# A fused decoder block on one core: the rotary projections of the cross-attention moved to the end of a step and into two banks of the transposed scores, and the users of one shared PSUM bank put in another order

## The chip, the cores and the metric

The kernel runs on one core of a Trainium2 chip. The metric is the device time of one execution in microseconds (us). The kernel before took 308.36 us (median of three runs, 308.3 to 308.81).

## The reference, cut to what matters

Three sublayers follow one another on `x` of 16 x 64 x 256 (1024 tokens of 256 features): a gated scan with ternary weights, a cross-attention with rotary embedding, and a gated feed-forward net in fp8. The change lies in the attention alone:

```python
q = proj(Wq, bq, layernorm(x));  k = proj(Wk, bk, ctx);  v = proj(Wv, bv, ctx)   # 16 x (64 x 256)
q = rope(q, 4);  k = rope(k, 4)              # 8 heads of 8 channels, rotary on 4 of them
scores = einsum('bhqd,bhkd->bhqk', q, k) / sqrt(8)
p = softmax(scores, axis=-1)                  # over 256 keys
out = einsum('bhqk,bhkd->bhqd', p, v)
x = x + proj(Wo, bo, out)
```

## The kernel before, in words

**Tiles and steps.** A sample is a 64 x 256 matrix, and two samples fill a tile of 128 partitions (`NT` = 8 tiles). The attention is a pipeline of eight steps, one for each tile `j`. Every engine has its own `step(i, c)` with j = 2i + c, unrolled for j = 0, 5, 6 and 7, and a hardware loop over the pairs (1, 2) and (3, 4). The order of the work on each engine is written out by hand, and engines wait on one another's semaphores. Engines work their queues in order: a wait holds everything behind it.

**What step j does.** Scores are computed twice. The *scores* of tile j+1 (`score`, L1631), queries on partitions, go to banks 0 and 1 in turn, and VectorE takes the row maxima (`maxima`, L1198, one reduction of 128 x 512 for each bank, 16 in a step). The maxima go back through TensorE and ScalarE into the query stack. The *turned* scores of tile j (`turned`, L1652), keys on partitions and maxima already subtracted, go to banks 2 to 5: q = 1 takes banks 4 and 5, q = 0 takes banks 2 and 3. ScalarE takes their exponential (`exps`, L792). TensorE multiplies with the values (`weigh`, L1669, bank 6). Below, **c0 to c7** are the eight calls of `turned` in a step (u = 0 to 3, q = 1 then 0); each also issues one pair of scores of tile j+1, which VectorE reads as reduction pair **D0 to D7** (`more(u, pair)`).

**Bank 7 is serial.** On TensorE nine short pieces of a step use bank 7 in turn, and each waits until the reader of the one before is done (`take`). In order: `values` after c0, `maxima(i, c, 1)` after c1, `project_qk(1)` of tile j+3 after c2, `divide(j-1, 1)` after c3, `back(j-1)` after c4, `maxima(i, c+1, 0)` after c5, `output(j-1)` after c6, `project_qk(0)` of tile j+3 and `divide(j, 0)` after c7. Between two calls of `turned` there is always a `weigh`.

**The rotary chain of a tile.** VectorE normalises the tile (`stats`, `moments`, `normalise`; GpSimd computes the power between). `project_qk(qk)` (L1509) writes the product and its swapped copy; VectorE multiplies with the rotary table (`cossin`, L1103); GpSimd adds twice (`rotate`, L490 and L492); ScalarE rounds to fp16 (`high`, L684); GpSimd subtracts (`low`, L502); SyncE copies the result into the stacks (`keys`, `queries`), which the scores of tile j+3 read in step j+2. In the prologue, `project_qk` of tile 2 runs between the first scores, and those of tiles 0 and 1 use banks 4 and 5 already.

**Tail.** `variances(*FSPAN[0])` on VectorE takes the statistics of tiles 0 to 5 for the feed-forward net at the start of step 7.

Of the kernel before, what the change touches and what calls it, by code (L numbers as in the profile page):

```python
# [23 lines left out]
NT = TOK // P  # L24
# [44 lines left out]
def decoder(nc, x, ctx, w_in, w_dt, w_x, w_out, chan, norm_w, att_qk, att_w, att_b, rope, ident, w_gate, w_lin, out):  # L69
# [4 lines left out]
    with ExitStack() as es:  # L74
# [7 lines left out]
        ps = es.enter_context(nc.psum_tensor("ps", [P, 8, 512], F32))  # L82
# [195 lines left out]
        e_ok = sem("e_ok")  # L278
# [272 lines left out]
        def _(act):  # L551
# [124 lines left out]
            def high(qk, i, c):  # L676
                j, slot = 2 * i + c, c % 2
                act.wait_ge(qk_add[qk], 2 * j + 2)
                if not (isinstance(j, int) and j < 2):
                    k = i + c // 2  # L680
                    for b in range(2):
                        act.wait_ge(st_in[slot][b], 16 * 4 * k)
                        act.wait_ge(k_in[slot][b], 16 * 3 * k)
                act.activation(qkp[slot][:, 0, qk], rot[qk], ACT.Copy).then_inc(qk_hi[qk], 1)  # L684
# [103 lines left out]
            def exps(j, u, q):  # L788
                act.wait_ge(t_full, 8 * j + 2 * u + (1 - q) + 1)
                if not (isinstance(j, int) and j < 1):  # L790
                    act.wait_ge(pv_ok, 4 * j + u - 3)
                act.activation(pt[2 * u + q], ps[:, 2 + 2 * q:4 + 2 * q, :], ACT.Exp).then_inc(e_ok, 1)  # L792
# [7 lines left out]
            def back(j):  # L800
                act.wait_ge(at_full, j + 1)
                if not (isinstance(j, int) and j < 1):
                    act.wait_ge(wo_full, j)
                act.activation(attT, ps[:, 7, 0:D], ACT.Copy).then_inc(at_read, 1)
# [6 lines left out]
            def step(i, c, last=9):  # L811
                j = 2 * i + c
                first = isinstance(j, int) and j == 0
                exps(j, 0, 1)
                if last > 2:
                    high(0, i, c + 2)
                values(i, c)
                exps(j, 0, 0)
                if not first:
                    weighted(j - 1, 1)  # L820
                maxima(i, c, 1)
                exps(j, 1, 1)
                exps(j, 1, 0)
                exps(j, 2, 1)
                if not first:
                    back(j - 1)
                exps(j, 2, 0)
                weighted(j, 0)
                if last > 1:
                    maxima(i, c + 1, 0)  # L830
                exps(j, 3, 1)
                if last > 3:
                    high(1, i, c + 3)
                exps(j, 3, 0)

            step(0, 0)
            with act.Fori(0, 2) as i:
# [51 lines left out]
        def _(dve):  # L889
# [208 lines left out]
            def cossin(qk, j):  # L1098
                dve.wait_ge(qk_full[qk], j + 1)
                if not (isinstance(j, int) and j < 1):  # L1100
                    dve.wait_ge(qk_add[qk], 2 * j)
                bank = 4 + qk if isinstance(j, int) and j < 2 else 7
                dve.tensor_tensor(tqk[qk], ps[:, bank, :].rearrange("p (a t) -> p a t", a=2), ropet[:],  # L1103
                                  ALU.mult).then_inc(qk_read[qk], 1)

            norm(0)
# [125 lines left out]
            def variances(a, b):  # L1232

                dve.wait_ge(x2_ok, b + 1)
                for j in range(a, b):
                    dve.bn_stats(fst[:, j], R[:, j]).then_inc(f_st, 1)
                dve.wait_ge(f_st, b)
                for j in range(a, b):
                    dve.bn_aggr(fmv[:, j], fst[:, j]).then_inc(f_ag, 1)
                dve.wait_ge(f_ag, b)  # L1240
                dve.tensor_scalar(fve[:, a:b], fmv[:, a:b, 1], EPS, None, ALU.add).then_inc(f_ve, 1)

            def step(i, c, last=9):

                j = 2 * i + c
                first = isinstance(j, int) and j == 0

                def more(u, pair):
                    if last > 1:
                        maxima(j + 1, u, pair)  # L1250

                if last == 1:
                    variances(*FSPAN[0])
                if last > 3:
                    stats(j + 3)
                    dve.wait_ge(n_st, j + 4)
                more(0, 0)
                if last > 3:
                    moments(j + 3)
                more(0, 1)  # L1260
                if last > 3:
                    normalise(j + 3)
                more(1, 0)
                if last > 3:
                    cossin(1, j + 3)
                more(1, 1)
                if not first:
                    divide(j - 1, 1)
                more(2, 0)
                more(2, 1)  # L1270
                more(3, 0)
                if not first:
                    residual(j - 1)
                more(3, 1)
                if last > 3:
                    cossin(0, j + 3)
                divide(j, 0)
# [61 lines left out]
        def _(pe):  # L1339
# [154 lines left out]

            def project_qk(qk, i, c):
                j, slot = 2 * i + c, c % 2
                first = isinstance(j, int) and j < 2
                if not first:
                    take(qk_read[qk], j + 1)
                elif j == 0:  # L1500
                    pe.wait_ge(bcl_ok, NT)
                else:
                    pe.wait_ge(qk_read[qk], j)
                bank = 4 + qk if first else 7
                pe.wait_ge(x1n_ok, j + 1)
                pe.wait_ge(ctxt_in[slot], 16 * (i + c // 2 + 1))
                for r in range(2):
                    for k, src in enumerate((x1n, ctxt[slot])):
                        last = pe.matmul(ps[64 * k:64 * k + 64, bank, r * D:(r + 1) * D], attqk[:, k, qk, r], src,  # L1509
                                         start=True, stop=True)  # L1510
                last.then_inc(qk_full[qk], 1)
# [128 lines left out]
            def turned(i, c, u, q, beside):  # L1640

                j, slot, b, hg = 2 * i + c, c % 2, u // 2, u % 2
                n = 2 * u + 1 - q
                if hg == 0 and q == 1:
                    pe.wait_ge(m_in[slot][b], 16 * (i + c // 2 + 1))
                if not (isinstance(j, int) and 8 * j + n < 2):
                    pe.wait_ge(e_ok, 8 * j + n - 1)
                first = score(i, c + 1, u, 2 * (1 - q)) if beside else iter(())
                for k in range(2):
                    for g in (2 * q, 2 * q + 1):  # L1650
                        head = slice(32 * g, 32 * g + 32)
                        last = pe.matmul(ps[:, 2 + g, k * D:(k + 1) * D], kst[slot][head, b, hg, k * P:(k + 1) * P],  # L1652
                                         qst[slot][head, b, hg, :], start=True, stop=True)
                    scored = next(first, None)
                last.then_inc(t_full, 1)
                if beside:
                    scored.then_inc(s_full, 1)
                    scores(i, c + 1, u, 1 - q, (1,))
# [63 lines left out]
            def step(i, c, last=9):  # L1722
                j = 2 * i + c
                first = isinstance(j, int) and j == 0
                for u in range(4):
                    before = (i, c, u - 1) if u else (i, c - 1, 3)
                    turned(i, c, u, 1, last > 1)
                    if u or not first:
                        weigh(*before, 0)
                    if u == 0:  # L1730
                        values(i, c)
                    if u == 1 and last > 3:
                        project_qk(1, i, c + 3)
                    if u == 2 and not first:
                        back(j - 1)
                    if u == 3 and not first:
                        output(j - 1)
                    turned(i, c, u, 0, last > 1)
                    if u or not first:
                        weigh(*before, 1)  # L1740
                    if u == 0:
                        maxima(i, c, 1)
                    if u == 1 and not first:
                        divide(j - 1, 1)
                    if u == 2 and last > 1:
                        maxima(i, c + 1, 0)
                    if u == 3 and last > 3:
                        project_qk(0, i, c + 3)
                divide(j, 0)

            for qk in range(2):
                pe.wait_ge(qk_read[qk], 2)
            step(0, 0)
            with pe.Fori(0, 2) as i:
                bank7[0] = (nm_read, 4 * i + 1)
# [144 lines left out]
```

## Time and profile before

| | |
|---|---|
| median of three runs | 308.36 us |
| profiled execution, device time | 311.31 us |
| profiled execution, first to last instruction (span) | 309.4 us |
| mean granted TensorE clock | 0.916 |
| TensorE matmul / weight load busy | 237.0 / 127.0 us |
| VectorE busy | 242.4 us |
| ScalarE busy | 193.2 us |
| GpSimd busy | 92.3 us |
| attention pipeline (step 0 begins, step 7 ends) | about 157 to 277 us |

Busy time is summed over instructions of one execution. Matmuls overlap in the array and their ends are modelled, so a busy TensorE is not one at its peak. "Idle" beside a row is the time in which the engine stood still before it, and the arrow names what ended that.

### The profile page before, as it was taken

The page shows a single profiled execution, that of the slowest core. Times are in us where ns is not written, and L with a number is a line of the kernel's source. Part 1 is how long each engine was busy: PE and PEld are TensorE (multiplying, and loading weights), DVE is VectorE, ACT ScalarE, POOL GpSimd, SP SyncE. Part 2 cuts the span into 40 slices and gives each one's busy share as a digit, 9 for nine tenths or more (in the row PEclk, how much of TensorE's full clock was granted, in tenths as well). Part 3 has the DMA queues.
Part 4 walks back from the last instruction along what each step waited for, and adds up shares of the span by engine and source line. Part 5 has one row for each costly group of instructions (what it writes and reads, how often), then busy time and mean ns, then how long its engine had stood idle before and what let it go on. Part 6 is the DMA issues. An engine that isn't in the chain of part 4 may idle for free. (4 is left out here: it accounts for less than half of the span.)

```text
span 309.4 us, 6208 instructions
## 1 busy us (share of the span) xinstructions
PE 237.0 (77%) x2090; PEld 127.0 (41%) x2090; DVE 242.4 (78%) x486; ACT 193.2 (62%) x291; POOL 92.3 (30%) x140
## 2 busy tenths in 40 slices
PE   0196188894868938735889898989898999987994
PEld 0152145443536524421333333333333443436994
DVE  4859977988698999968777787879787888735653
ACT  2559045557898979370155676767676878883562
POOL 6963993000050003435231423323231800101000
PEclk9999759997697999967558999999999999999999
DMA  7950000056005000011101111111111110000111
GB/s 229 387 174 1 0 1 2 1 179 228 0 3 188 0 0 2 17 38 38 48 2 40 50 45 46 41 31 51 31 48 33 38 41 26 3 0 2 36 51 53
DMA packets 14895, 17.06 MB, mean 55 GB/s; under 512 B 2568, under 2 KB 12824, under 8 KB 14872
## 3 DMA queue, kind: packets, MB, share of 16 engines
q1 hardware_dynamic: 14872, 16.75, 16.7%
q8 instruction: 14, 0.23, 0.3%
q14 instruction: 9, 0.07, 0.1%
HBM read 10.30 MB, written 1.05 MB: 37 GB/s over the span
## 5 line engine op out<-in xcount | busy, mean ns | idle before, releaser
L1198 DVE TENSOR_REDUCE mx<-ps 128x2 f16<-128x512 f32 x128 | 81.7, 686 | 5.6 <-PE ps L1631 3.4
L1631 PE MATMUL ps<-xpp 32*128 32x256 f16 x256 | 42.9, 293 | 7.9 <-DVE mx L1198 6.9
L792 ACT ACTIVATE xc<-ps 128x1024 f32<-128x1024 f32 x32 | 32.2, 1015 | 24.0 <-PE ps L1652 23.8
L1383 PE MATMUL ps<-W,xq 128*128 128x512 bf16 x96 | 25.7, 414 | 2.3 <-DVE W L952 1.4
L1652 PE MATMUL ps<-xpp 32*128 32x256 f16 x256 | 27.0, 281 | 0.0
L490 POOL TENSOR_TENSOR taps<-taps 128x256 f32<-128x256 f32 x16 | 11.6, 726 | 41.4 <-DVE taps L1103 41.4
L1631 PEld LDWEIGHTS ps<-xpp 32*128 32x128 f16 x256 | 12.2, 94 | 23.4 <-DVE mx L1198 20.9
L1669 PE MATMUL ps<-xc,dtt 128*32 128x256 f32 x256 | 21.0, 399 | 0.8 <-ACT cc L798 0.6
L502 POOL TENSOR_TENSOR xpp<-taps,xpp 128x256 f16<-128x256 f32 x16 | 11.6, 728 | 32.7 <-ACT xpp L684 32.7
L1509 PE MATMUL ps<-xmw,attqk 128*64 128x256 f32 x64 | 19.7, 439 | 1.7 <-DVE xmw L1096 1.7
L1509 PE MATMUL ps<-taps,attqk 128*64 128x256 f32 x64 | 19.7, 439 | 0.0
L792 ACT ACTIVATE pp<-ps 128x1024 f32<-128x1024 f32 x16 | 16.4, 1023 | 5.3 <-PE ps L1652 5.3
L1103 DVE TENSOR_TENSOR taps<-ps,ropet 128x512 f32<-128x512 f32 x16 | 10.9, 689 | 8.7 <-PE ps L1509 8.1
L792 ACT ACTIVATE al<-ps 128x1024 f32<-128x1024 f32 x16 | 16.2, 1010 | 1.8 <-PE ps L1652 1.4
L1315 DVE TENSOR_TENSOR uu<-ps,uu 128x1024 fp8e4<-128x1024 f32 x8 | 9.8, 1225 | 9.3 <-ACT uu L862 6.5
L1781 PE MATMUL ps<-bb,w8g 128*128 128x128 fp8e4 x256 | 15.8, 219 | 0.0
L1383 PEld LDWEIGHTS ps<-W,xq 128*128 128x128 bf16 x96 | 9.5, 105 | 14.5 <-issue 2.5
L461 POOL TENSOR_TENSOR nrs<-nve,nhalf 128x1 f32<-128x1 f32 x8 | 4.8, 603 | 34.5 <-DVE nve L1089 34.5
L1781 PEld LDWEIGHTS ps<-bb,w8g 128*128 128x128 fp8e4 x256 | 15.1, 98 | 0.1
L1377 PE MATMUL ps<-identf,xt 128*128 128x128 f32 x32 | 6.4, 353 | 11.1 <-ACT xt L604 11.1
L1470 PE MATMUL ps<-xpp,taps 128*128 128x512 f32 x32 | 14.5, 594 | 0.0
L1345 PE MATMUL ps<-asum,ones 128*128 128x1 f32 x8 | 1.8, 291 | 16.1 <-ACT W L563 16.1
(176 smaller groups left out, 568.8 us busy)
## 6 DMA issues: line engine op xcount, KB each, us to landing
xpp<-xpp SPq DMA_DIRECT2D x96, 32.0 KB, 1.9
W<-w_x SPq DMA_DIRECT2D x1, 2048.0 KB, 12.5
W<-w_gate SPq DMA_DIRECT2D x1, 2048.0 KB, 7.5
X<-x_in SPq DMA_DIRECT2D x2, 512.0 KB, 4.7
W<-w_dt SPq DMA_DIRECT2D x1, 1024.0 KB, 8.0
W<-w_lin SPq DMA_DIRECT2D x1, 1024.0 KB, 10.0
X<-ctx_in SPq DMA_DIRECT2D x1, 1024.0 KB, 5.6
taps<-X SPq DMA_DIRECT2D x8, 128.0 KB, 2.0
```

The lines of the kernel that those rows point to most:

```text
L490: pool.tensor_tensor(rot[qk], tqk[qk][:, 0], tqk[qk][:, 1], ALU.add).then_inc(qk_add[qk], 1)
L502: pool.tensor_tensor(qkp[slot][:, 1, qk], rot[qk], qkp[slot][:, 0, qk], ALU.subtract).then_inc(qk_lo[qk], 1)
L792: act.activation(pt[2 * u + q], ps[:, 2 + 2 * q:4 + 2 * q, :], ACT.Exp).then_inc(e_ok, 1)
L1103: dve.tensor_tensor(tqk[qk], ps[:, bank, :].rearrange("p (a t) -> p a t", a=2), ropet[:], ALU.mult).then_inc(qk_read[qk], 1)
L1198: dve.tensor_reduce(mx[b][:, hg, :, 2 * pair + e], ps[:, e, :].rearrange("p (q k) -> p q k", q=2), AX, ALU.max, negate=True).then_inc(s_re ...
L1383: last = pe.matmul(ps[:, bank + i, :], xq[:, g // 2, k, t * P:(t + 1) * P], w3(first, k, n, slice(c0, c0 + INNER)), start=k == 0, stop=k = ...
L1470: last = pe.matmul(ps[:, CONV[h] + ct % 2, :], taps[:, ct, k], xpp[:, h, ct, :, k:k + T], start=k == 0, stop=k == 3)
L1509: last = pe.matmul(ps[64 * k:64 * k + 64, bank, r * D:(r + 1) * D], attqk[:, k, qk, r], src, start=True, stop=True)
L1631: yield pe.matmul(ps[:, g % 2, q * D:(q + 1) * D], qst[slot][head, b, hg, q * P:(q + 1) * P], kst[slot][head, b, hg, :], start=True, stop= ...
L1652: last = pe.matmul(ps[:, 2 + g, k * D:(k + 1) * D], kst[slot][head, b, hg, k * P:(k + 1) * P], qst[slot][head, b, hg, :], start=True, stop ...
L1669: last = pe.matmul(ps[32 * g:32 * g + 32, 6, hg * D:(hg + 1) * D], vst[slot][:, b, k, GRP * hg + g, :], pt[2 * u + g // 2][:, g % 2, k * D ...
L1781: last = pe.matmul(ps[:, bank + t // 4, (t % 4) * P:(t % 4 + 1) * P], w8g[:, side, k, t * P:(t + 1) * P], x3T[c % 2][:, k], start=k == 0, ...
```

## The change

Nothing is computed otherwise. (1) `project_qk` always writes bank 4 (queries) or bank 5 (keys). Both calls of a step stand after c7 and its `weigh`, keys first. (2) In place of the turn at bank 7 they wait for the exponentials of c6 (`e_ok` of 8(j-3)+7), and c0 of the next step waits until VectorE has read both (`qk_read` of j+3); the single wait ahead of step 0 goes. (3) The other seven users of bank 7 keep their cyclic order, but `divide(j-1, 1)` now follows c2 and `back(j-1)` follows c3. (4) VectorE: both `cossin` stand at the end of the step, `normalise` after D6, `moments` after D1, `divide(j-1, 1)` between D2 and D3, and in step 7 `variances` follows `divide(6, 1)`. (5) ScalarE: `high(0)` moves behind the exponentials of c3, `back` ahead of those of c4, `high(1)` to the very end of the step.

```diff
@@ scalar, step @@
                 exps(j, 0, 1)
-                if last > 2:
-                    high(0, i, c + 2)
                 values(i, c)
...
                 exps(j, 1, 0)
-                exps(j, 2, 1)
+                if last > 2:
+                    high(0, i, c + 2)
                 if not first:
                     back(j - 1)
+                exps(j, 2, 1)
                 exps(j, 2, 0)
                 weighted(j, 0)
                 if last > 1:
                     maxima(i, c + 1, 0)
                 exps(j, 3, 1)
+                exps(j, 3, 0)
                 if last > 3:
                     high(1, i, c + 3)
-                exps(j, 3, 0)
@@ vector, cossin @@
-                bank = 4 + qk if isinstance(j, int) and j < 2 else 7
-                dve.tensor_tensor(tqk[qk], ps[:, bank, :].rearrange("p (a t) -> p a t", a=2), ropet[:],
+                dve.tensor_tensor(tqk[qk], ps[:, 4 + qk, :].rearrange("p (a t) -> p a t", a=2), ropet[:],
@@ vector, step @@
-                if last == 1:
-                    variances(*FSPAN[0])
                 if last > 3:
                     stats(j + 3)
                     dve.wait_ge(n_st, j + 4)
                 more(0, 0)
+                more(0, 1)
                 if last > 3:
                     moments(j + 3)
-                more(0, 1)
-                if last > 3:
-                    normalise(j + 3)
                 more(1, 0)
-                if last > 3:
-                    cossin(1, j + 3)
-                more(1, 1)
                 if not first:
                     divide(j - 1, 1)
+                more(1, 1)
+                if last == 1:
+                    variances(*FSPAN[0])
                 more(2, 0)
                 more(2, 1)
                 more(3, 0)
+                if last > 3:
+                    normalise(j + 3)
                 if not first:
                     residual(j - 1)
                 more(3, 1)
+                if last > 3:
+                    cossin(1, j + 3)
                 if last > 3:
                     cossin(0, j + 3)
                 divide(j, 0)
@@ tensor, project_qk @@
-                first = isinstance(j, int) and j < 2
-                if not first:
-                    take(qk_read[qk], j + 1)
-                elif j == 0:
+                if isinstance(j, int) and j < 1:
                     pe.wait_ge(bcl_ok, NT)
                 else:
                     pe.wait_ge(qk_read[qk], j)
-                bank = 4 + qk if first else 7
+                if not (isinstance(j, int) and j < 3):
+                    pe.wait_ge(e_ok, 8 * (j - 3) + 7)
+                bank = 4 + qk
@@ tensor, turned @@
+                if u == 0 and q == 1 and not (isinstance(j, int) and j > NT - 3):
+                    for qk in range(2):
+                        pe.wait_ge(qk_read[qk], j + 3)
@@ tensor, step: the loop over u is written out @@
+                turned(i, c, 0, 1, last > 1)
+                if not first:
+                    weigh(i, c - 1, 3, 0)
+                values(i, c)
+                turned(i, c, 0, 0, last > 1)
+                if not first:
+                    weigh(i, c - 1, 3, 1)
+                maxima(i, c, 1)
+                turned(i, c, 1, 1, last > 1)
+                weigh(i, c, 0, 0)
+                if not first:
+                    divide(j - 1, 1)
+                turned(i, c, 1, 0, last > 1)
+                weigh(i, c, 0, 1)
+                if not first:
+                    back(j - 1)
+                turned(i, c, 2, 1, last > 1)
+                weigh(i, c, 1, 0)
+                turned(i, c, 2, 0, last > 1)
+                weigh(i, c, 1, 1)
+                if last > 1:
+                    maxima(i, c + 1, 0)
+                turned(i, c, 3, 1, last > 1)
+                weigh(i, c, 2, 0)
+                if not first:
+                    output(j - 1)
+                turned(i, c, 3, 0, last > 1)
+                weigh(i, c, 2, 1)
+                if last > 3:
+                    project_qk(1, i, c + 3)
+                if last > 3:
+                    project_qk(0, i, c + 3)
                 divide(j, 0)
 
-            for qk in range(2):
-                pe.wait_ge(qk_read[qk], 2)
             step(0, 0)
```

## Rows read from the trace of the kernel before

**Rows 1.** Stages: step 0, step 3, step 5; window, length, busy by engine, clock.

```profile
157.00:174.00 17.00, 15.74 (x147) 6.20 (x147) 12.54 (x23) 10.40 (x15) 4.83 (x8) 0.76 0.10 28
...
206.80:223.30 16.50, 15.09 (x175) 6.38 (x174) 13.74 (x28) 11.45 (x17) 4.88 (x8) 1.00 0.14 41
...
239.70:252.80 13.10, 12.25 (x158) 5.35 (x150) 11.30 (x21) 10.84 (x16) 6.79 (x5) 1.00 0.13 37
```

**Rows 2.** Timeline of VectorE in step 3: start, length, what, idle before it.

```profile
206.76 0.26 DVE L1205 RECIPROCAL rec<-ps 128x16 f32<-128x16 f32 x1 [0.75 <-PE ps L1693]
...
208.15 1.29 DVE L1198 TENSOR_REDUCE mx<-ps 128x2 f16<-128x512 f32 x2 [0.25 <-DVE nst L1084]
...
209.66 1.29 DVE L1198 TENSOR_REDUCE mx<-ps 128x2 f16<-128x512 f32 x2
210.87 0.41 DVE L1096 TENSOR_SCALAR xmw<-R,nmv,nrs 128x256 f32 x1
...
213.13 0.69 DVE L1103 TENSOR_TENSOR taps<-ps,ropet 128x512 f32<-128x512 f32 x1 [0.66 <-PE ps L1509]
...
218.32 1.29 DVE L1198 TENSOR_REDUCE mx<-ps 128x2 f16<-128x512 f32 x2 [0.23 <-PE ps L1631]
220.01 0.48 DVE L1217 SCALAR_TENSOR_TENSOR R<-ps,bo,R 128x256 f32 x1 [0.40 <-PE ps L1707]
...
223.28 0.26 DVE L1205 RECIPROCAL rec<-ps 128x16 f32<-128x16 f32 x1 [0.75 <-PE ps L1693]
```

**Rows 3.** Timeline of TensorE in the same step.

```profile
207.93 0.71 PE L1616 MATMUL ps<-attw,xmw 128*128 128x128 f32 x4
...
209.82 0.64 PE L1669 MATMUL ps<-al,dtt 128*32 128x256 f32 x8
210.27 0.39 PE L1683 MATMUL ps<-identh,mx 128*4 128x128 f16 x4
...
211.91 0.43 PE L1509 MATMUL ps<-xmw,attqk 128*64 128x256 f32 x1
...
212.92 0.28 PE L1652 MATMUL ps<-xpp 32*128 32x256 f16 x2
...
213.26 0.64 PE L1669 MATMUL ps<-xc,dtt 128*32 128x256 f32 x8
213.95 0.65 PE L1693 MATMUL ps<-identf,cc 128*128 128x128 f32 x4
214.54 0.28 PE L1652 MATMUL ps<-xpp 32*128 32x256 f16 x2
...
217.85 0.28 PE L1652 MATMUL ps<-xpp 32*128 32x256 f16 x2
...
219.16 0.70 PE L1707 MATMUL ps<-cc,attw 128*128 128x256 f32 x2
```

**Rows 4.** Timeline of ScalarE in the same step.

```profile
210.60 0.60 ACT L798 ACTIVATE cc<-ps 128x512 f32<-128x512 f32 x1 [0.35 <-PE ps L1669]
211.10 0.57 ACT L786 ACTIVATE xpp<-ps 4x512 f16<-4x512 f16 x1
```

**Rows 5.** Timeline of GpSimd in the same step.

```profile
213.90 0.73 POOL L490 TENSOR_TENSOR taps<-taps 128x256 f32<-128x256 f32 x1 [2.92 <-DVE taps L1103]
```

**Rows 6.** SyncE's issues in the same step.

```profile
213.35 1.75 SPq L339 DMA_DIRECT2D xpp<-xpp  x3
...
217.06 0.53 SPq L347 DMA_DIRECT2D xpp<-xpp  x1
```

**Rows 7.** DMA issues on the page: count, KB each, median us to landing.

```profile
xpp<-xpp SPq DMA_DIRECT2D x96, 32.0 KB, 1.9
```

**Rows 8.** Timeline of TensorE in the prologue's end and in step 0.

```profile
156.56 0.59 PE L1719 MATMUL ps<-attb,attw 128*128 128x1 f32 x2 [0.79 <-DVE taps L1103]
...
162.37 0.69 PE L1509 MATMUL ps<-xmw,attqk 128*64 128x256 f32 x1
...
164.28 0.39 PE L1652 MATMUL ps<-xpp 32*128 32x256 f16 x2
```

More of the change, by code:

```diff
@@ L1724, in step @@
                 first = isinstance(j, int) and j == 0
[L1725 to L1748, printed above, removed]
+                turned(i, c, 0, 1, last > 1)
```

## The prediction

> **What bounds the kernel now.** I read the page's busy shares first, then the busy time by stage, then the timelines of each engine through one step. The shares say only that TensorE and VectorE are both near 77% of the span. The stages say more: the five steps that project (0 to 4) take about 16.5 us each, step 5, which doesn't, 13.1 [rows 1]. In a projecting step VectorE is busy 13.74 of 16.5 us, ScalarE 11.45, GpSimd 4.88. So VectorE is nearest to the bound, yet it stands still for almost 3 us, and that idle time is all there is to win.
>
> The timelines show why it stands still. VectorE has only the two score banks as a store: one reduction pair. While TensorE does something long, VectorE drains the pair in 1.2 us (209.66 to 210.87, rows 2) and waits. In the step shown it waits 0.66 us ahead of the first rotary product, 0.75 us ahead of the reciprocal at the end, 0.40 ahead of the residual, 0.25 behind the statistics [rows 2], with a few of 0.1 to 0.25 more. The 0.75 is a serial chain on bank 7: TensorE may not start `divide(j, 0)` until VectorE has read the projection ahead of it in the same bank.
>
> **Rules for a step, from rows.** I write the new order out as a schedule. All prices are start to start, at full clock.
> - TensorE: a call of `turned` with its scores 0.34 when nothing blocks it, and a projection 1.01 (211.91, 212.92, 213.26, rows 3). The other pieces take 0.07 less than their row's length (`divide` 213.95 to 214.54 with 0.65): `divide` 0.59, `weigh` 0.57 (0.45 ahead of fp16 transposes), `values` 0.64, `maxima` 0.32, `output` 0.63 [rows 3]; `back`, with half the transposes of `divide`, 0.37 by estimate.
> - VectorE: a pair 1.21, moments 0.30, normalise 0.32, rotary product 0.61 (its 0.69 less the overlap of 0.08 that pairs show), reciprocal and product 0.49, residual 0.40, statistics with their own wait 0.66 [rows 2].
> - Links: D can begin 0.47 after its call of `turned` began (217.85 to 218.32, rows 2, 3). The next call can't end before VectorE has read the pair: D0 at 208.15, next `weigh` at 209.82, so D + 1.67 [rows 2, 3]. A projection's start to its rotary product is 1.22 (211.91 to 213.13), `divide` to reciprocal 0.70, output to residual 0.85 (219.16 to 220.01) [rows 2, 3]. The end of c1 to the weighted copy on ScalarE is 0.78 (209.82 to 210.60), and that copy with the next one 1.07 [rows 3, 4].
>
> As a test I ran the old order through these rules: 16.3 us for a step, where the reciprocals at the ends of two steps lie 16.52 apart (206.76 and 223.28, rows 2). The rules run 0.1 to 0.2 short in a step.
>
> **The new order, time 0 at the start of c7.** `weigh` to 0.97. The wait for the exponentials of c6 costs nothing: they were given 1.5 us earlier. Keys 0.97 to 1.98, queries to 2.99, `divide(j, 0)` to 3.6: bank 7 is long free. VectorE ends D7 at 1.82, multiplies the keys at 2.19 and the queries at 3.20, the reciprocal at 3.81. Its wait of 0.75 is gone, for the division no longer stands behind a read of the same bank. The new wait of c0 ends at 3.95, 0.35 after `divide`: it is a cost, and everything on TensorE is queued behind it, but VectorE is busy until the statistics end at 4.9 anyway, and its first scores are ready at 4.42. D0 4.97, c1 ends 6.7, D1 6.25. `moments` behind D1, c2 starts at 7.47, D2 7.94. `divide(j-1, 1)` needs the copy of the maxima out of bank 7: c1's end at 6.7 plus 0.78 plus 1.07 gives 8.6, while its `weigh` ends at 8.48: a stall of 0.14. Reciprocal 9.31, D3 9.80, D4 11.04 (`back` fits ahead of c4), D5 12.50, D6 13.93, c6 ends 14.2, `output`, normalise hides at 15.1 ahead of the residual at 15.58, D7 15.98, and c7 at 15.36. A period of **15.36, with what the rules run short 15.5**, against 16.5. So VectorE's idle time falls by one microsecond: the hole of a projection in mid-step (0.66) and the serial chain at the end (0.75) go, and about 0.4 of new waits comes back.
>
> **The sum.** Steps 1 to 4: 4 x 1.0 = 4.0 us. Step 0 runs in part at half clock (mean granted 0.76, rows 1), and its first projection takes 1.91 us there (162.37 to 164.28, rows 8), with VectorE empty. Behind c7 both projections run at full clock. That is 1.91 less 1.01, plus half of the other steps' gain: 1.4. In the prologue the bias product waits 0.79 us for the last rotary product, which shares bank 7 [rows 8]; now only c0 waits for that product, and the bias product's own half microsecond lies ahead of it: 0.5 earlier. Step 5 begins without the old chain and gains 0.4; step 6 gains nothing: its waits only change places. In step 7 `variances` moves behind a division, but by the code nothing asks for its result before the first normalised tile of the feed-forward net, behind step 7's last division: nothing. The feed-forward net is untouched. Sum 6.3, less 0.1 for the copy below: 6.2 us of a span of 309.4, so 303.2; on the median of 308.36 it gives **302.2 us** (the profiled execution ran 1.0% above that median, which changes a difference of 6 by nothing).
>
> **Costs that hide, and what hides them.** ScalarE: `high(1)` stands at the end of a step and holds the next step's first exponential. GpSimd's first addition begins 0.77 after the keys' product does, and each takes 0.73 [rows 2, 5], so `high` starts at about 4.5 and the exponential at 4.9 instead of 4.42. Behind it are `values` and the exponential of c1, whose scores come at 6.15: the delay of 0.4 is absorbed there. If the additions took 0.6 more, each microsecond beyond would reach the weighted copy, and so `divide(j-1, 1)`. `high(0)` now runs at 10.6, two microseconds later against c0. SyncE then issues seven stack copies in 4.24 us (213.35 to 217.06 + 0.53, rows 6), from 11.7 to 15.9, and the large ones land 1.9 later [rows 7], at 17.9, where the next c0 wants them at 19.3: 1.4 us of cover. The second copy of the maxima is the tightest: released at 8.6, landed at 10.5 if it takes those 1.9, and c4 wants it at 10.57. Bounds: 0 if it lands in 1.9 or less, 0.4 in each of five steps if it takes 2.3; I take 0.1 in all.
>
> **Bounds.** Per projecting step the unknowns are the added waits: from 0.3 better (the stall at `divide` and the 0.35 at c0 fully covered, step 15.1) to 0.5 worse (the copies above late, step 15.9). Over five steps: 300.9 to 304.5.
>
> **Rivals.**
> - *The gain stays small, 304.5 to 307.* ScalarE's late exponential, or the late `high(0)`, becomes the bound: the step is then paced by the rotary chain through four engines (projection, product, two additions, rounding) that now runs at a step's border. For: GpSimd's additions begin 1.9 us later against the border than before. Against: ScalarE has 5 us idle in a step [rows 1]. A slip of 0.6 in each step leaves 3 us: 305.3.
> - *Slower: the stack copies miss c0.* Place: SyncE's queue between `low(0)` and c0. Price: whatever exceeds 1.4 us of cover, in five steps. It decides from 1.4 + 1.2 us of added delay, for instance if landing took 4.5 instead of 1.9 us; then 310 us. Against it: the same copies land in 1.9 today, and two such sets of copies fill only 8.5 us of SyncE's step [rows 6].
> - *Slower by the clock.* The granted clock was 1.00 in steps 3 and 5, 0.76 in step 0 [rows 1]. If the bunched wait at the border brought TensorE down to 1.2 GHz for part of each step, projections would cost 1.91 for 1.01 and the step some 2 us more: 312. The Trainium skill speaks for that ("TensorE: Matmul & The Clock Gate", "A second HAM failure mode: psum-queue depth-cycling"): cycling through PSUM banks with small idle gaps made the clock swing between its levels. The trace disagrees so far: TensorE stands still for the serial bank at step 3's end, long enough to starve VectorE for 0.75 us [rows 2], and the clock was 1.00 [rows 1].
> - *More gain, 299 to 300.9:* c0's wait hidden and the clock up earlier in step 0.
>
> **How the numbers follow.** Forecast (300.9 to 304.5) 0.66; small gain 0.13; more gain 0.08; stack copies late 0.06; clock 0.04; no net change (the waits return to exactly where they were) 0.03. The range of 80% takes in the forecast and the nearer part of the two neighbours: 300.3 to 305.3. A difference of 0.2% (0.6 us) is about what a measurement of this kernel can tell from none. Faster by more: 0.87. Within: 0.03. Slower: 0.10.
>
> **What would show it.** Step length from reciprocal to reciprocal of 15.4 to 15.5 us in steps 1 to 4; VectorE's wait of 0.75 ahead of `divide(j, 0)` gone; TensorE idle some 0.3 us ahead of c0, ended by the query product of `cossin`; no wait at c4 for a DMA; `high(1)` the last row of ScalarE's step with a wait of about 2 us for GpSimd ahead of it; steps 6 and 7 and the 34 us behind as they were. I am wrong if projecting steps stay above 16 us, if rows of `turned` wait for a DMA, or if the granted clock leaves 1.00 after step 0.

## The result and the profile after

The changed kernel took 305.23 us (median of ten runs, 304.99 to 307.44), the kernel before 308.88 beside it (ten runs, 308.22 to 311.05). The ratio is 0.9897, interval 0.9867 to 0.9927: 2.3 to 4.1 us faster. Forecast were 6.2 us. The direction was right, the size was not.

The two profiled executions differ by 6.0 us (spans 309.4 and 303.4), which looks like the forecast and isn't. The profiled execution of the kernel before was a long one (311.31 us, more than any of the ten above). The attention begins with VectorE's first reduction, at 140.89 in one trace and 138.65 in the other. Nothing ahead of that was changed, so 2.24 of the 6.0 us don't come from the change. From that reduction to the end it is 168.5 us before and 164.8 after: 3.8 us, in line with the medians (3.65).

Here is the timeline of VectorE in step 3 of the changed kernel, which answers to [rows 2] (start, length, what, idle before it):

```profile
201.52 0.25 DVE L1204 RECIPROCAL rec<-ps 128x16 f32<-128x16 f32 x1
...
202.90 2.48 DVE L1197 TENSOR_REDUCE mx<-ps 128x2 f16<-128x512 f32 x4 [0.25 <-DVE nst L1084]
...
207.35 0.26 DVE L1204 RECIPROCAL rec<-ps 128x16 f32<-128x16 f32 x1 [0.25 <-PE ps L1694]
...
210.54 2.69 DVE L1197 TENSOR_REDUCE mx<-ps 128x2 f16<-128x512 f32 x4 [0.22 <-PE ps L1629]
...
213.62 0.48 DVE L1216 SCALAR_TENSOR_TENSOR R<-ps,bo,R 128x256 f32 x1
...
215.54 1.46 DVE L1102 TENSOR_TENSOR taps<-ps,ropet 128x512 f32<-128x512 f32 x2 [0.24 <-PE ps L1507]
216.92 0.25 DVE L1204 RECIPROCAL rec<-ps 128x16 f32<-128x16 f32 x1
```

The waits of 0.66 and 0.75 us are gone: the two rotary products follow each other, and the reciprocal follows them with no idle time. A new wait of 0.25 stands ahead of the other reciprocal. TensorE waits 0.25 to 0.35 us ahead of c0 in steps 1 to 5, where the forecast had 0.35. From reciprocal to reciprocal it is 15.40 us here, against 16.52. The four steps 1 to 4 take 15.29, 15.32, 15.40 and 15.32, where the old ones take 16.35, 16.38, 16.52 and 16.38.

TensorE at the border of steps 5 and 6 shows what went wrong:

```profile
244.59 0.66 PE L1694 MATMUL ps<-identf,cc 128*128 128x128 f32 x4
246.67 0.28 PE L1653 MATMUL ps<-xpp 32*128 32x256 f16 x2 [1.43 <-DMA xpp<-xpp]
```

c0 of step 6 waits 1.43 us for a DMA into the stacks. GpSimd and SyncE ahead of it:

```profile
239.35 0.67 POOL L502 TENSOR_TENSOR xpp<-taps,xpp 128x256 f16<-128x256 f32 x1 [3.50 <-ACT xpp L684]
```

```profile
240.05 1.76 SPq L339 DMA_DIRECT2D xpp<-xpp  x3
241.86 1.86 SPq L346 DMA_DIRECT2D xpp<-xpp  x3
243.76 0.53 SPq L347 DMA_DIRECT2D xpp<-xpp  x1
244.34 0.52 SPq L353 DMA_DIRECT2D xpp<-xpp  x1
```

GpSimd waited 3.50 us for ScalarE's `high(0)`. Then seven stack copies and the copy of the maxima are issued one behind the other, the last at 244.34. By the code the turned scores of c0 wait for that last one (`m_in`), so the stack copies hold c0 by holding the copy behind them.

The table sets the terms side by side, from the timelines of VectorE (reciprocals) and TensorE (c0):

| stretch | before | after | difference | forecast |
|---|---|---|---|---|
| first reduction to c0 of step 0 | 16.20 | 15.72 | -0.48 | -0.5 |
| c0 to the last reciprocal of step 0 | 16.94 | 16.54 | -0.40 | -1.4 |
| steps 1 to 4 | 65.63 | 61.33 | -4.30 | -4.0 |
| step 5 | 13.15 | 13.15 | 0 | -0.4 |
| step 6 | 12.73 | 14.09 | +1.36 | 0 |
| step 7 and the rest | 43.86 | 43.92 | +0.06 | 0 |

The last term of the forecast's sum, 0.1 for a late copy of the maxima at c4, has no line of its own: no `turned` at c4 waits for a DMA in the changed kernel.

### The profile page after: what moved, and what is told of

It reads as the page before. It is cut to its first block and busy times, and to the rows that moved or that the text cites. A ratio compares the mean times of both kernels' runs of the same rounds, so it can differ in the third digit from the quotient of the medians.

```text
span 303.4 us, 6225 instructions
## 1 busy us (share of the span) xinstructions
PE 234.2 (77%) x2090; PEld 125.3 (41%) x2090; DVE 243.0 (80%) x486; ACT 191.8 (63%) x291; POOL 92.4 (30%) x140
## 2 busy tenths in 40 slices
DMA packets 14896, 17.06 MB, mean 56 GB/s; under 512 B 2569, under 2 KB 12825, under 8 KB 14873
## 5 line engine op out<-in xcount | busy, mean ns | idle before, releaser
L684 ACT ACTIVATE xpp<-taps 128x256 f16<-128x256 f32 x16 | 6.6, 412 | 27.9 <-POOL taps L492 27.9
L1670 PE MATMUL ps<-xc,dtt 128*32 128x256 f32 x256 | 22.2, 421 | 1.4 <-ACT cc L798 1.3
L1629 PEld LDWEIGHTS ps<-xpp 32*128 32x128 f16 x256 | 12.1, 94 | 20.8 <-DVE mx L1197 17.9
L502 POOL TENSOR_TENSOR xpp<-taps,xpp 128x256 f16<-128x256 f32 x16 | 11.7, 728 | 29.2 <-ACT xpp L684 29.2
L1507 PE MATMUL ps<-xmw,attqk 128*64 128x256 f32 x64 | 17.7, 419 | 1.7 <-DVE xmw L1096 1.7
L792 ACT ACTIVATE al<-ps 128x1024 f32<-128x1024 f32 x16 | 16.2, 1013 | 3.1 <-PE ps L1653 3.0
L1507 PE MATMUL ps<-taps,attqk 128*64 128x256 f32 x64 | 17.7, 419 | 0.0
L1653 PEld LDWEIGHTS ps<-xpp 32*128 32x128 f16 x256 | 8.4, 93 | 18.8 <-issue 11.6
L1788 PE MATMUL ps<-bb,w8g 128*128 128x128 fp8e4 x256 | 15.8, 219 | 0.0
```

What stands on the lines that cost most here:

```text
L502: pool.tensor_tensor(qkp[slot][:, 1, qk], rot[qk], qkp[slot][:, 0, qk], ALU.subtract).then_inc(qk_lo[qk], 1)
L1629: yield pe.matmul(ps[:, g % 2, q * D:(q + 1) * D], qst[slot][head, b, hg, q * P:(q + 1) * P], kst[slot][head, b, hg, :], start=True, stop= ...
L1670: last = pe.matmul(ps[32 * g:32 * g + 32, 6, hg * D:(hg + 1) * D], vst[slot][:, b, k, GRP * hg + g, :], pt[2 * u + g // 2][:, g % 2, k * D ...
L1788: last = pe.matmul(ps[:, bank + t // 4, (t % 4) * P:(t % 4 + 1) * P], w8g[:, side, k, t * P:(t + 1) * P], x3T[c % 2][:, k], start=k == 0, ...
```

## The experiments

All kernels but two (the queries' projection alone, with and without a filler) are edits of the changed kernel. Each ran in interleaved rounds with the kernel before on the same chip. Beside ratios I compare traces by **c0 to end** (start of c0 in step 0 to the last instruction), which leaves out the chance ahead of the attention: 152.3 us in the kernel before, 149.0 in the changed one.

### The changed kernel again

> The changed kernel once more, beside the next three kernels, as their common reference: about 305.2 us, a ratio of 0.987 to 0.992 to the kernel before. Open here is TensorE's clock in step 0. [...]

305.95 us, ratio 0.9893 (0.9855 to 0.9931); c0 to end 148.96, and step 6 again took 13.99. TensorE's clock rose from half to full 12.6 us behind c0 of step 0, after 11.7 us in the first profile of the changed kernel and 8.0 in the kernel before. So the late rise came back; what causes it is asked below.

### `high(0)` early in step 5

```diff
                 maxima(i, c, 1)
+                if last == 3:
+                    high(0, i, c + 2)
                 exps(j, 1, 1)
                 exps(j, 1, 0)
-                if last > 2:
+                if last > 3:
                     high(0, i, c + 2)
```

> As the changed kernel, but ScalarE rounds the queries of tile 7 (high(0), step 5 alone) behind the copy of the maxima instead of behind the exponentials of c3. Theory A (the stack copies of step 5, issued late because of the late rounding, hold c0 of step 6): the 1.43 us wait for a DMA goes, VectorE's wait of 1.30 ahead of D0 goes, 1.3 to 1.5 us less than the changed kernel, about 303.8. Rival B (the queue of SyncE itself, seven copies at 0.6 us, is the bound whatever the release): the copies start when c3 has been issued in either case, the wait stays above 1 us and the time does not change.

304.27 us, ratio 0.9828 (0.9791 to 0.9866); c0 to end 147.86, 1.1 us less than the control. Step 6 takes 12.83 where it took 14.09, the other steps are as they were. The border of steps 5 and 6:

```profile
246.21 0.66 PE L1696 MATMUL ps<-identf,cc 128*128 128x128 f32 x4
246.80 0.28 PE L1655 MATMUL ps<-xpp 32*128 32x256 f16 x2
```

```profile
238.69 0.67 POOL L502 TENSOR_TENSOR xpp<-taps,xpp 128x256 f16<-128x256 f32 x1 [1.22 <-ACT xpp L684]
```

c0 follows `divide` with no wait. The copy of the maxima is issued 10.5 us behind c0 of step 5, where it was 11.9. Moving one rounding of 0.4 us, on an engine that is busy for 63% of the span, gives 1.1 us by the traces. Theory A holds, SyncE's queue alone isn't the bound. Step 5 still takes 13.15, so its missing 0.4 has nothing to do with the copies.

### `high(0)` early in all steps

```diff
                 maxima(i, c, 1)
+                if last > 2:
+                    high(0, i, c + 2)
                 exps(j, 1, 1)
```

> As the changed kernel, but high(0) stands behind the copy of the maxima in every step, not in step 5 alone. Theory A says that steps 1 to 4 have cover enough: the same as with step 5 alone, within 0.3 us. If ScalarE's 0.3 us there delays the exponential of c2 and what hangs on it, up to 0.3 us more in each of four steps.

304.65 us, ratio 0.9838 (0.9796 to 0.9881), c0 to end 147.81, steps 15.26, 15.33, 15.41, 15.33: the same as the run before, within 0.1 us. The looped steps had cover enough, and ScalarE's place for the rounding costs nothing.

### `high(0)` later in all steps

```diff
-                if last > 2:
-                    high(0, i, c + 2)
                 if not first:
                     back(j - 1)
                 exps(j, 2, 1)
+                if last > 2:
+                    high(0, i, c + 2)
                 exps(j, 2, 0)
```

> As the changed kernel, but the rounding of the queries comes one exponential later in every step (behind the first exponential of c4, with back ahead of it as it is not delayed). A dose for theory A: the copies start about 1 us later. By the changed kernel's trace the last copy of step 4 is issued at 229.56 and c0 starts at 232.43, so with the 2.3 us that the copy took in step 5 the cover is 0.5 us. Theory A: c0 of steps 2 to 5 waits 0.5 us for a DMA, c0 of step 6 1 us more than now: 3 us more in all, 308. Rival B (copies are not on the path in looped steps): only step 6 pays, 1 us more, 306.3.

308.77 us, ratio 0.9981 (0.9949 to 1.0013): the whole gain is lost. c0 to end 151.81, 2.8 us more than the control, where theory A said 3. The waits on TensorE in time order at c0 of steps 2 to 4:

```profile
187.07 0.28 PE L1653 MATMUL ps<-xpp 32*128 32x256 f16 x2 [0.74 <-DMA xpp<-xpp]
202.92 0.28 PE L1653 MATMUL ps<-xpp 32*128 32x256 f16 x2 [0.83 <-DMA xpp<-xpp]
218.48 0.28 PE L1653 MATMUL ps<-xpp 32*128 32x256 f16 x2 [0.74 <-DMA xpp<-xpp]
```

and of steps 5 and 6:

```profile
233.63 0.28 PE L1653 MATMUL ps<-xpp 32*128 32x256 f16 x2 [0.41 <-DMA xpp<-xpp]
248.41 0.28 PE L1653 MATMUL ps<-xpp 32*128 32x256 f16 x2 [2.10 <-DMA xpp<-xpp]
```

Only part of each wait reaches the step (steps 1 to 4 are 15.26, 15.75, 15.66 and 15.48, step 5 is 13.15), since some idle time stood there anyway.

That the sum came out near 3 is luck. Steps 2 to 5 lose 0.8 us in all where theory A said 2. Step 6 takes 16.07, 2.1 more than in the control where it said 1, and only 0.8 of that is a longer wait. The rest is TensorE's clock: behind the wait of 2.10 us it fell to half, at 248.65, and was full again at 252.05. A group of eight matmuls of `weigh` in step 5, and one behind the wait:

```profile
235.88 0.64 PE L1670 MATMUL ps<-al,dtt 128*32 128x256 f32 x8
...
248.97 1.08 PE L1670 MATMUL ps<-al,dtt 128*32 128x256 f32 x8
```

So theory A is right on what waits for what, but 1.3 us of the price in step 6 is the clock, seen in one profile. The changed order stands within about a microsecond of the edge at which the slower rival of the prediction begins in every step.

### `divide` and `back` at their old places

```diff
                 weigh(i, c, 0, 0)
-                if not first:
-                    divide(j - 1, 1)
                 turned(i, c, 1, 0, last > 1)
                 weigh(i, c, 0, 1)
                 if not first:
-                    back(j - 1)
+                    divide(j - 1, 1)
                 turned(i, c, 2, 1, last > 1)
                 weigh(i, c, 1, 0)
+                if not first:
+                    back(j - 1)
```

VectorE's `divide(j - 1, 1)` goes behind D3 and ScalarE's `back(j - 1)` behind the exponential of c4 with it.

> As the changed kernel, but divide(j-1, 1) and back(j-1) stay where they were (after c3 and after c4) on TensorE, VectorE and ScalarE. My schedule gives D4 at 11.4 instead of 11.0 in a step: 0.3 us more in each of steps 1 to 5, about 306.7. The rival: VectorE's wait of 0.25 to 0.40 ahead of that reciprocal in the changed kernel is a new wait, it goes, and the kernel is 0 to 1 us faster: the gain is the projections' alone.

304.82 us, ratio 0.9849 (0.9812 to 0.9885), c0 to end 148.32. The steps are 15.43, 15.36, 15.61, 15.36, 13.14 and 12.98. Steps 1 to 4 are 0.1 us longer each, not 0.3, so the new places are worth a third of what I gave them. Step 6 is 1.1 us shorter than in the changed kernel, so by the traces this kernel is 0.6 us faster than the control. That is in the range of the expectation's rival, but not by its mechanism, for steps 1 to 4 got longer. With `divide` out of the way c3 comes earlier, and so do its exponential, `high(0)` and the copies: the last is issued 11.44 us behind c0 of step 5, against 11.91, and c0 of step 6 waits only 0.27 us, by the profile for a reduction on VectorE. That explains 0.5 of the 1.1 us. For the rest, c0 starts 1.66 us after that issue here and 2.33 in the changed kernel; why isn't known. By the traces this part of the change pays 0.4 us in the loop and costs 1.1 in step 6, half of it through the rounding that hangs on c3.

### The queries' projection alone

This one is an edit of the kernel before: the keys' projection stays behind c2 in bank 7, with everything else in its old order.

```diff
-                if not first:
+                if not first and qk == 1:
                     take(qk_read[qk], j + 1)
...
+                if qk == 0 and not (isinstance(j, int) and j < 3):
+                    pe.wait_ge(e_ok, 8 * (j - 3) + 7)
-                bank = 4 + qk if first else 7
+                bank = 4 + qk if first or qk == 0 else 7
@@ turned @@
+                if u == 0 and q == 1 and not (isinstance(j, int) and j > NT - 3):
+                    pe.wait_ge(qk_read[0], j + 3)
```

> The kernel before, with one part of the change: only the projection of the queries, which already stood at the end of the step, goes to bank 4 instead of bank 7, and c0 waits for its reader. The chain of 0.75 us ahead of divide(j, 0) goes, the hole in mid-step stays. If the two holes count alike, half of the 1.08 us of a step: steps of 15.8 to 15.9 us and about 2 us less than before (ratio 0.993). The rival, that the bank alone does it (the keys' projection in mid-step costs nothing): 15.4. The other, that moving the keys does it all: 16.3. The clock in step 0 should rise 8 us behind c0, as in the kernel before, for the projection in mid-step is still there.

304.81 us, ratio 0.9856 (0.9826 to 0.9886), c0 to end 148.48. This small edit is at least as fast as the whole change: by the medians it gives 4.3 us where the expectation said about 2, which counted the steps alone. VectorE in step 3:

```profile
208.19 0.69 DVE L1103 TENSOR_TENSOR taps<-ps,ropet 128x512 f32<-128x512 f32 x1 [0.66 <-PE ps L1511]
...
216.89 0.69 DVE L1103 TENSOR_TENSOR taps<-ps,ropet 128x512 f32<-128x512 f32 x1
217.49 0.25 DVE L1205 RECIPROCAL rec<-ps 128x16 f32<-128x16 f32 x1
```

The hole in mid-step stays (0.66), the chain ahead of the reciprocal is gone. Steps take 15.61 in the mean, under the 15.8 to 15.9 of the expectation: 0.80 of the 1.08 us. The prologue (15.27 from the first reduction to c0, against 16.20) and step 0 (16.28 against 16.94) give 1.6 more. Step 6 takes 12.74, for `high(0)` stands early as in the kernel before.

### The keys' projection alone

```diff
+                serial = qk == 0 and not (isinstance(j, int) and j < 3)
...
+                elif serial:
+                    take(qk_read[qk], j + 1)
...
-                bank = 4 + qk
+                bank = 7 if serial else 4 + qk
```

> The counterpart of the run with the queries only: the changed kernel in everything, but from tile 3 on the queries' projection is back in bank 7 and takes its turn there, so divide(j, 0) again waits for its reader. If the two parts add up, the steps lose 0.8 us of their gain of 1.08: 16.1 us, with the wait of about 0.75 us ahead of the reciprocal back, and about 308 us. If the reader's wait is hidden now (VectorE has two products to do), steps stay near 15.4.

310.16 us, ratio 1.0024 (1.0001 to 1.0048), c0 to end 154.69. The steps take 16.08, 16.11, 16.25 and 16.11: 0.27 us less than before, and with the 0.80 of the queries it adds up to the 1.08. This kernel also has the new places of `divide` and `back`, so about 0.1 of the 0.27 is theirs, by the run with their old places. The wait is back behind the two products:

```profile
204.29 1.46 DVE L1103 TENSOR_TENSOR taps<-ps,ropet 128x512 f32<-128x512 f32 x2 [0.24 <-PE ps L1511]
206.50 0.26 DVE L1205 RECIPROCAL rec<-ps 128x16 f32<-128x16 f32 x1 [0.75 <-PE ps L1698]
```

It is slower than the forecast of 308. In its profile step 0 took 19.30 us from c0 to the reciprocal, 2.8 more than in the changed kernel, and the first 17.2 of them ran at half clock (next section). But the profiled execution is the longest of the twelve (311.63), and whether the clock explains the median too isn't shown.

### The clock in step 0

Two runs ask for it. The first puts TensorE's old work back into the middle of step 0, without use:

```diff
                 weigh(i, c, 0, 0)
+                if first:
+                    pe.wait_ge(mt_read, 2)
+                    for r in range(2):
+                        for k in range(2):
+                            pe.matmul(ps[64 * k:64 * k + 64, 7, r * D:(r + 1) * D], attqk[:, k, 1, r], ctxt[0],
+                                      start=True, stop=True)
```

> As the changed kernel, but in step 0 TensorE repeats a projection (the same four matmuls, written to bank 7 and read by nobody) where the kernel before had its own. Theory C (the late rise of the clock in step 0 comes from the missing work of TensorE there): full clock about 8 us behind c0 instead of about 12, and step 0 pays 1.9 us for the filler and gets back about 1.4, so the time rises by 0 to 0.8 us. Rival (a free grid decides): the rise stays at about 12 us and step 0 is 1.9 us longer.

306.76 us, ratio 0.9916 (0.9888 to 0.9944), c0 to end 149.54: 0.6 more than the control, as theory C said. Step 0 took 17.06, and the clock rose 8.0 us behind c0. The second fills TensorE's waits in the prologue:

```diff
+            def fill(n):
+                pe.wait_ge(xo_read, CT * 2 * HALVES)
+                for k in range(n):
+                    pe.matmul(ps[:, 2, :], W3[:, k * P:(k + 1) * P], W3[:, 0:512], start=True, stop=True)
+
             for u in range(4):
                 scores(0, 0, u, 0)
+                if u:
+                    fill(3)
                 if u == 2:
                     maxima(0, 0, 0)
                 scores(0, 0, u, 1)
+                fill(3)
```

> The changed kernel with high(0) of step 5 early, and in the attention's prologue three matmuls of 128 x 512 bf16 behind every pair of scores but the first, written to bank 2 and read by nobody (21 in all, 0.43 us each at half clock, 0.21 at full). If TensorE's waiting between the scores is what brings the clock down ahead of step 0, the clock stays at or returns to full before c0: step 0 takes 15.4 instead of 16.5 us and the projections of the prologue 1.0 instead of 1.9, in all 1 to 3 us less than without the filler. If the clock falls anyway, the filler costs 1 to 3 us.

303.48 us, ratio 0.9806 (0.9774 to 0.9838), c0 to end 145.86: 2.0 us less than the same kernel without the filler. The prologue is 0.5 us longer (16.2 from the first reduction to c0, against 15.7), which leaves 1.5 us by the traces. The medians, 0.9828 and 0.9806 from two jobs, have overlapping intervals and don't show the filler's share by themselves. The stages of four kernels, cut near the places where the granted clock changes (window, length, busy TensorE, loads, VectorE, ScalarE, GpSimd, then the clock). The kernel before:

```profile
157.10:165.00 7.90, 7.90 (x61) 3.16 (x64) 5.50 (x12) 4.23 (x8) 2.12 (x4) 0.50 0.05 18
165.00:174.00 9.00, 7.74 (x90) 2.96 (x86) 7.04 (x12) 6.17 (x8) 2.60 (x4) 1.00 0.14 36
```

The changed kernel:

```profile
154.40:162.30 7.90, 7.90 (x64) 2.79 (x64) 5.84 (x12) 5.54 (x9) 2.42 (x4) 0.50 0.05 18
162.30:166.10 3.80, 3.80 (x41) 1.39 (x44) 2.40 (x5) 2.71 (x5) 0.19 (x1) 0.50 0.13 33
166.10:170.90 4.80, 4.54 (x44) 1.99 (x40) 4.07 (x7) 2.01 (x3) 0.69 (x1) 0.99 0.16 41
```

The burst in step 0:

```profile
156.60:165.00 8.40, 8.40 (x64) 3.29 (x64) 4.79 (x10) 4.39 (x7) 1.94 (x3) 0.53 0.05 17
165.00:173.60 8.60, 8.10 (x92) 3.42 (x88) 7.51 (x13) 5.65 (x8) 1.36 (x2) 1.00 0.11 30
```

The filler in the prologue:

```profile
147.20:155.70 8.50, 7.48 (x48) 2.81 (x46) 6.42 (x12) 1.00 (x2) 2.12 (x3) 1.00 0.12 36
155.70:160.90 5.20, 4.60 (x52) 2.05 (x56) 4.86 (x11) 4.40 (x7) 2.01 (x3) 0.98 0.01 4
160.90:164.30 3.40, 3.40 (x36) 0.70 (x36) 2.25 (x5) 2.02 (x4) 0.67 (x1) 0.54 0.17 51
```

The granted clock (0.50 is 1.2 GHz, 1.00 is 2.4 GHz) rises behind c0 of step 0 after the times in this table, read from windows of 0.1 us:

| kernel | projection or burst in mid-step 0 | rise behind c0 | c0 to reciprocal |
|---|---|---|---|
| before | yes | 8.0 | 16.94 |
| queries alone | yes | 7.8 | 16.28 |
| burst | yes | 8.0 | 17.06 |
| changed (two profiles), `high(0)` in three places, `divide` and `back` at old places | no | 11.7 to 12.6 | 16.54 or 16.55 |
| keys alone | no | 17.2 | 19.30 |
| filler in the prologue | no | full at c0, half from 4.9 to 8.3 | 14.61 |

With the projection or its stand-in the clock rose at 7.8 to 8.0 in three profiles of three, without it never before 11.7 in seven of seven. Those three also had a stretch at full clock early in the prologue (141.2 to 144.6 in the kernel before). It isn't the cause: the first profile of the changed kernel had one too (138.9 to 142.3), and so had that of the keys alone, and both rose late. That the missing work delays the rise is shown, by one profile for each of the three kernels that have it. Why the keys-alone kernel needed 17.2, with the same order in step 0 up to its last projection, isn't, and one profile of it is no distribution.

### Two more with the filler

The first adds the filler to the kernel with the queries alone. The second weights it to the front:

```diff
-                if u:
-                    fill(3)
+                if u:
+                    fill(2)
...
-                fill(3)
+                fill(4 if u < 2 else 2)
```

> The run with the queries' projection alone moved, with the filler of 21 matmuls in the prologue added. It keeps the keys' projection in mid-step. The filler brought full clock before c0 with the other order; here the projection of 1.0 us in mid-step 0 should keep it, so step 0 takes 15.6 instead of 16.3 us, the steps 15.6 and step 6 12.7: about 1 us less than without the filler, near 303.

304.69 us, ratio 0.9847 (0.9811 to 0.9884). In its profile the clock stayed full from 146.9 to the end, step 0 took 14.27 and c0 to end 146.84, 1.6 less than without the filler. The prologue takes 0.9 of that back (16.2 from the first reduction to c0, against 15.3), and the 0.7 that is left is less than these runs resolve: 304.69 and 304.81 us. The forecast had left out what the filler costs the prologue.

> The changed kernel with high(0) of step 5 early and a filler with more weight on the first two pairs of the prologue (four matmuls behind their second scores, two elsewhere, 18 in all instead of 21). If what TensorE does before about 147 brings the clock up, the rise in the prologue stays and the prologue itself is up to 1 us shorter than with 21; total 302 to 303. If not, step 0 is back at 16.5 us.

303.42 us, ratio 0.9808 (0.9779 to 0.9837), c0 to end 147.01, step 0 15.74. The prologue is only half a microsecond shorter than with 21 (c0 at 154.39 with the first reduction at 138.65, 15.7 us; 16.2 us with 21), and step 0 is 1.1 us longer: the clock rose in the prologue, but fell again in step 0 for longer. From the first reduction to the end it is 162.8 us, with 21 it was 162.1, without filler 163.6; the medians show no difference between the two fillers. The two kernels with a filler and `high(0)` early have the lowest ratios of the study, 0.9806 and 0.9808, where the changed kernel has 0.9893; the interval of `high(0)` early alone (0.9791 to 0.9866) overlaps theirs.

## Why the prediction was right or wrong

**What bounds it, and the schedule of a step: right.** Rows and links taken from one step gave 15.36, corrected 15.5; measured 15.33 in the mean of four. The old chain of 0.75 and the mid-step hole of 0.66 went, and the new wait at `divide(j-1, 1)` is there with 0.25 to 0.40 us on VectorE. The correction for what the rules ran short was not needed. But the shares were not alike: the bank of the queries alone carries 0.80 of the 1.08 us and all the rest of the new order 0.27, 0.1 of it by the new places of `divide` and `back`, where the prediction treated them as one thing.

**The prologue: right.** 0.48 for 0.5.

**The cover of the stack copies: wrong, by 1.36 us.** The prediction reckoned 1.4 us of cover (the large ones land "at 17.9, where the next c0 wants them at 19.3") in a step of 15.4 us. It used that cover for all steps that make copies. But step 5 makes copies too (for tile 7) and doesn't project, so it is 2.3 us shorter, and 1.4 less 2.3 is a miss of about 0.9. [Rows 1] had the 13.10 us of step 5 in its third line. The rival was named with its place and its mechanism, but priced "in five steps" that all had cover, and step 5 was left out. The dose (`high(0)` an exponential later) shows the rest: it delays the copies of a long step by 1.1 us and c0 waits 0.4 to 0.8 for them, so the cover of the long steps is under 1 us, not 1.4. I had counted only the large copies. The copy of the maxima queues behind them and is the last to be issued (244.34), and c0 started 2.3 us after that issue where I had reckoned 1.9. The rival's example was added up wrong as well: a landing of 4.5 us is 1.2 beyond the cover, five times that on 302.2 is 308.2 and not 310.

**Step 0: wrong, by 1.0 us.** The sum took the projection out of mid-step at half clock and gave 1.4 us for it. What it held fixed was the moment at which the clock rises. The rise moved from 8.0 to 11.7 us behind c0, and c4 to c6 ran at half clock instead. From c2 to c3 TensorE won 1.85 us (2.16 against 4.01), from c3 to c7 it lost 1.17 (6.83 against 5.66), and 0.4 was left at the reciprocal. The burst run shows the link. The prediction did name the clock as a rival, but as a fall in the steady steps by bank waits, and there the granted clock of the changed kernel stayed at 1.00, as [rows 1] said. The Trainium skill's rule on bank cycling ("TensorE: Matmul & The Clock Gate", "A second HAM failure mode: psum-queue depth-cycling") had no part in it: that trace has no fall of the clock behind 166.2.

**Step 5: 0.4 forecast, 0 measured,** also with the copies in time. By c0 alone the step is 0.25 shorter (c0 at 232.43, and the end of `divide` would have allowed the next at 245.24, so 12.81 against 13.06), by VectorE's reciprocals it isn't. The old chain ended at the reciprocal of step 4, so its gain is already in that step; the 0.4 counts it once more from TensorE's side. This is read from the times, no run tests it.

**The execution it was made against.** The forecast called the 1% by which the profiled execution exceeded the median harmless for a difference. It was harmless for the sum, but it makes the after-trace look like a hit. Only the stretch from VectorE's first reduction on, ahead of which nothing was changed, could be compared.

The sum of the misses is 1.36 + 1.0 + 0.4 us, less 0.3 that steps 1 to 4 gave beyond the forecast: 2.5 us, the difference between 6.2 and 3.7.

**The band it fell into.** 305.23 us is outside the forecast's 300.9 to 304.5 (five times 0.3 and 0.5 about 302.2 would be 300.7 to 304.7) and in the band of the first rival, 304.5 to 307. That rival named the late `high(0)`, but as a bound that lengthens each step by 0.6. The steps were 15.33 us, so its number fits without its mechanism.

## What to carry to other kernels

When a step is moved later in a pipeline, reckon the cover of what hangs on it against the shortest step that still does it, with the last transfer in the queue and not the largest; here one rounding of 0.4 us in one unrolled step was worth 1.1 us. Split a change into its parts before keeping all of it: the bank of one projection carried three quarters of the gain of each step, and the rest of the new order gave its own back and 1.0 us more by the traces (first reduction to end 163.75 with the queries alone, 164.75 in the changed kernel), which the medians don't resolve. And a stage that runs at half clock is no place for a sum with fixed prices: taking work out of it can delay the rise and cost most of what the work cost.

## What the runs showed of the hardware

TensorE's clock stayed at 1.2 GHz although its rows, whose ends are modelled, left almost no gap. In the run with the keys alone its matmul rows filled the time, yet the clock was 0.50 for 17 us:

```profile
155.00:164.00 9.00, 8.99 (x74) 3.05 (x75) 6.94 (x14) 6.25 (x9) 2.66 (x4) 0.50 0.05 18
164.00:172.00 8.00, 8.00 (x68) 3.13 (x66) 4.54 (x9) 4.01 (x5) 0.00 (x0) 0.50 0.16 42
```

Steps 1 to 4 of every kernel ran at 1.00 with TensorE busy for less of its time (rows of 14.36 in 15.40 us of step 3 of the changed kernel). Filler of 128 x 512 matmuls that nobody reads, in waits of the prologue, brought the clock up ahead of step 0 in three profiles of three and gave 1.5, 0.8 and 0.7 us net by the traces. Once it was up behind step 0, the clock fell in one profile alone, behind the wait of 2.10 us with `high(0)` late; behind four waits of 1.29 to 1.43 us at the same place in other kernels it stayed at 1.00. Where c0 waited for the copy of the maxima (4 KB), it started 1.66 to 2.33 us after that copy's issue, 2.33 in the changed kernel and 1.67 (246.74 to 248.41) with `high(0)` late.
